# Cross-attention in fp32: where the image parts of V stand in TensorE's order, and how one Q product is cut up

### Which function is being tuned?

```python
text, ip_h = encoder_hidden_states[:, :69], encoder_hidden_states[:, 69:]
q = split_heads(hidden_states @ w_q)
k, v = split_heads(text @ w_k), split_heads(text @ w_v)
out_text = merge_heads(sdpa(q, k, v))
k_ip, v_ip = split_heads(ip_h @ w_k_ip), split_heads(ip_h @ w_v_ip)
out_ip = merge_heads(sdpa(q, k_ip, v_ip, mask=mask_ip))   # boxes on a 64 x 32 grid
out = (out_text + out_ip) @ w_out + b_out + hidden_states
```

### Which lines change?

Q of unit 1 is made in pieces of nine, three and three matmuls instead of seven, four and four. For V of groups 0 and 1, the image part moves to the end of the step before, right behind K's image part; ScalarE's copy of it moves along, behind the copy of K's image part. In steps 1 and 2 the fold then stands directly behind V's text part, and Q is made in pieces of five and ten instead of four, five and six. Two waits are added so that bank 6 and the copied piece stay in order. V of groups 2 to 4 is made as before.

```diff
--- before.py
+++ after.py
@@ -468,7 +468,7 @@
                 if c <= KD:
                     if c + AHEAD_K < KD:
                         copy_k(c + AHEAD_K)
-                    if c > 0:
+                    if c > 2:
                         copy_v_part(c - 1)
                     if c > 2:
                         o_high(c - 2)
@@ -487,6 +487,7 @@
                             high(job)
                     if c + AHEAD_K + 1 < KD:
                         copy_k_part(c + AHEAD_K + 1)
+                        copy_v_part(c)
                 else:
                     o_high(c - 2)
                     if exists(c + AHEAD_S):
@@ -781,10 +782,14 @@
                 pe.wait_ge(wv_loaded[V_SLOT[g]], 16 * (V_ROUND[g] + 1))
                 if g >= 1:
                     pe.wait_ge(v_copied, g)
+                if g < 2:
+                    pe.wait_ge(v_part_copied, g + 1)
                 text_part(v_place, wv_raw[:, V_SLOT[g], :, :])
 
             def v_image(g):
                 pe.wait_ge(wvi_loaded[V_SLOT[g]], 16 * (V_ROUND[g] + 1))
+                if g >= 1:
+                    pe.wait_ge(v_copied, g)
                 image_part(V_BANK, wvi_raw[:, V_SLOT[g], :, :], v_part_made)
 
             def v_fold(g):
@@ -802,15 +807,15 @@
                 for n in range(WARM):
                     nc.tensor.matmul(ps[:, WARM_BANK, 0:P], q[:, 0, 0:P], q[:, 0, 0:P], start=True, stop=True)
                 make_q(0, whole)
-                make_q(1, whole[0:7])
+                make_q(1, whole[0:9])
                 pe.wait_ge(ctx_loaded, 16)
                 k_image(0)
                 for half in range(2):
                     k_text(0, range(KC // 2 * half, KC // 2 * half + KC // 2))
                 k_fold(0)
-                make_q(1, whole[7:11])
+                make_q(1, whole[9:12])
                 make_scores(0)
-                make_q(1, whole[11:15])
+                make_q(1, whole[12:15])
                 k_text(1)
                 k_image(1)
                 k_text(2)
@@ -826,9 +831,13 @@
                     k_fold(c + AHEAD_K)
                 if c == 0:
                     make_q(c + AHEAD_Q, whole)
+                elif c < 3:
+                    v_text(c - 1)
+                    v_fold(c - 1)
+                    make_q(c + AHEAD_Q, whole[0:5])
+                    v_turn(c - 1)
+                    make_q(c + AHEAD_Q, whole[5:15])
                 else:
-                    if c < 3:
-                        v_text(c - 1)
                     v_image(c - 1)
                     make_q(c + AHEAD_Q, whole[0:4])
                     v_fold(c - 1)
@@ -840,6 +849,7 @@
                 if c < 2:
                     k_text(c + AHEAD_K + 1)
                     k_image(c + AHEAD_K + 1)
+                    v_image(c)
                 elif c < KD:
                     v_text(c)
 
```

### What does the profiler show before the change?

How to read it: one execution, slowest core, us unless ns; L and a number is a source line. 1 busy time by engine, 2 the same in 40 slices (tenths; PEclk the granted TensorE clock), 3 DMA queues, 4 the chain that set the end, 5 groups by cost and what they waited for, 6 DMA issues and landing times.

```text
span 396.2 us, 10790 instructions
## 1 busy us (share of the span) xinstructions
PE 391.4 (99%) x4452; PEld 291.4 (74%) x4452; DVE 338.4 (85%) x459; ACT 129.5 (33%) x196; POOL 154.0 (39%) x127
## 2 busy tenths in 40 slices
PE   8999999999999999999999999999999999999996
PEld 7788787777777677777777677777777677776775
DVE  5589788989998999999999999999999998999523
ACT  6245343544324322333223322333223322232100
POOL 0143643595425722562226532462226532222200
PEclk9999999999999999999999999999999999999999
DMA  8999964675548644764467454664467544444565
GB/s 292 409 325 311 268 183 117 203 206 169 179 140 240 173 138 129 216 191 133 132 190 218 130 140 134 225 177 125 124 214 201 133 134 127 138 148 121 147 170 216
DMA packets 42993, 72.96 MB, mean 184 GB/s; under 512 B 10560, under 2 KB 10688, under 8 KB 42944
## 3 DMA queue, kind: packets, MB, share of 16 engines
q1 hardware_dynamic: 37824, 67.02, 55.1%
q10 hardware_dynamic: 5120, 5.25, 5.3%
HBM read 35.53 MB, written 10.49 MB: 116 GB/s over the span
## 4 chain that ended last, share of the span: by engine, by line
PE 93%; DMA 2%; SPq 2%; DVE 2%; issue 0%
PE ps L658 67%; PE ps L709 10%; PE ps L695 9%; PE ps L748 5%; DMA wki_raw<-in_w_k_ip 2%; PE ps L754 1%; SPq L265 1%; SPq L285 1%; DMA prob_k<-prob_t 1%; DVE prob_t L554 0%; DVE text_max L518 0%; PE ps L777 0%; DVE prob L524 0%; PE ps L797 0%; SPq L247 0%
## 5 line engine op out<-in xcount | busy, mean ns | idle before, releaser
L364 POOL TENSOR_TENSOR prob<-prob,rden 128x1104 f32<-128x1104 f32 x40 | 82.2, 2055 | 197.5 <-DVE rden L547 197.5
L554 DVE STREAM_TRANSPOSE prob_t<-prob 128x1536 f32<-128x1536 f32 x40 | 70.7, 1766 | 0.4 <-POOL prob L366 0.4
L405 ACT ACTIVATE prob<-prob 128x1232 f32<-128x1232 f32 x40 | 50.0, 1249 | 59.4 <-DVE prob L535 59.4
L518 DVE TENSOR_REDUCE text_max<-ps 128x16 f32<-128x1104 f32 x40 | 52.1, 1302 | 15.6 <-PE ps L695 15.1
L658 PEld LDWEIGHTS ps<-x_hi,wq_hi 128*128 128x128 f32 x200 | 34.6, 188 | 32.8 <-issue 27.8
L658 PE MATMUL ps<-x_hi,wq_hi 128*128 128x512 f32 x200 | 58.7, 416 | 0.0
L448 ACT ACTIVATE o_hi<-ps 128x512 fp32r<-128x512 f32 x40 | 23.6, 591 | 100.1 <-PE ps L709 96.5
L658 PE MATMUL ps<-o_hi,wo_hi 128*128 128x512 f32 x200 | 55.8, 392 | 0.0
L658 PE MATMUL ps<-o_hi,wo_lo 128*128 128x512 f32 x200 | 55.1, 389 | 0.0
L658 PE MATMUL ps<-o_lo,wo_hi 128*128 128x512 f32 x200 | 55.1, 389 | 0.0
L658 PE MATMUL ps<-x_hi,wq_lo 128*128 128x512 f32 x200 | 54.1, 393 | 0.0
(11 more groups left out here) (58 smaller groups left out, 341.3 us busy)
## 6 DMA issues: line engine op xcount, KB each, us to landing
prob_k<-prob_t SPq DMA_DIRECT2D x320, 64.0 KB
stage<-in_x SPq DMA_DIRECT2D x40, 256.0 KB, 3.7
res<-in_x SPq DMA_DIRECT2D x35, 256.0 KB
out_tiles<-res SPq DMA_DIRECT2D x35, 256.0 KB, 2.3
prob_k<-prob_t ACTq DMA_DIRECT2D x160, 32.0 KB
wki_raw<-in_w_k_ip SPq DMA_DIRECT2D x5, 512.0 KB, 6.6
wv_raw<-in_w_v SPq DMA_DIRECT2D x5, 512.0 KB, 5.6
wvi_raw<-in_w_v_ip SPq DMA_DIRECT2D x5, 512.0 KB, 7.5
```

The lines of the kernel that those rows point to most:

```text
L364: nc.gpsimd.tensor_tensor(e[:, :, 0:TEXT], e[:, :, 0:TEXT], rden[:, par, 0, :].unsqueeze(2).to_broadcast([P, QT * HG, TEXT]), ALU.mult)
L405: nc.scalar.activation(prob[:, c % 2, :, 0:TOKENS], prob[:, c % 2, :, 0:TOKENS], ACT.Exp).then_inc(exp_done, 1)
L518: nc.vector.tensor_reduce(text_max[:, par, :, :], s[:, :, :, 0:TEXT], AX_X, ALU.max).then_inc(text_max_done, 1)
L554: nc.vector.transpose(prob_t[:, c % 2, :, :, :].rearrange("p k n r -> p n k r"), prob[:, c % 2, :, :].rearrange("p n (k r) -> p n k r", r= ...
```

### How fast was the old version?

| what | value |
|---|---|
| time, median of 3 runs | 398.84 us (398.68 to 399.76) |
| profiled execution, own time | 397.95 us |
| its span | 396.2 us |
| TensorE (PE) busy | 391.4 us, 99% of the span |
| VectorE (DVE) busy | 338.4 us, 85% |
| ScalarE (ACT) busy | 129.5 us, 33% |
| GpSimd (POOL) busy | 154.0 us, 39% |
| chain that ended last | PE 93%, DMA 2%, SP's queue 2%, DVE 2% |
| granted TensorE clock | 1.0 |
| TensorE's listed waits in the whole span | 1.0 us for the first memset, 0.3 us for the first image weights of K (`wki_raw`) |

### What was predicted before the run?

TensorE, busy 99% of the span, was taken to bound the kernel. Savings of 0.4 us (Q of unit 1) and 0.2 us (V's folds) made 0.6 us off 398.84, given as 398.3 us, range 397.5 to 398.9.

### Faster or slower?

The kernel needs nearly the same time, 0.35% less.

The changed kernel took 397.74 us (median of 9 runs, 397.02 to 399.74), the kernel before 398.85 us (median of 9, 398.49 to 400.08). The ratio is 0.9965, with a 95% interval of 0.9951 to 0.9979: 0.35% faster, 0.8 to 2.0 us. The forecast was 398.3 us, 0.5 us faster.

What follows compares the result with a forecast made beforehand.

Steps and rivals of the forecast that it cites:

- its own sum of 0.6 us: Whole kernel: 0.4 us from Q of unit 1 plus 0.2 us from V's fold, off 398.84 us.
- the pieces of Q: Q of unit 1: two more matmuls fill 0.44 us of slack ahead of K's image part, saving about 0.42 us.
- The step that failed: V's image part of groups 0 and 1: same work behind another image part, no extra cost, counted as 0.
- The other half of the forecast for V: V's fold of groups 0 and 1: 0.23 us between pieces of Q, 0.14 behind a text part; about 0.2 saved.
- The price of 0.14 us for a fold behind a text part: Taken from K's fold right behind a text part, against 0.23 us for V's fold between pieces of Q.
- the slack of 0.44: TensorE ahead of K's image part: Q matmuls issued by about 11.07 us, image part began at 11.51, released by its weights.
- No wait for the copy of K: Behind K's fold: the three-matmul piece ends near 15.05 us, K's copy is done by 14.70, so no wait.
- That it would reach the end: Most of the gain lies ahead of the steady stage, where TensorE hardly waits, so it should reach the kernel's end.
- The feared lateness of V's image weights and of ScalarE's copies: Either comes too late in its new place; TensorE waits a microsecond or two, about 400.2 us; slower by over 0.3%: 0.06.

### Why the prediction missed the size of the gain

**The forecast.** 398.3 us, 0.5 us faster than 398.84, and most likely within 0.3%. Measured were 397.74 us and a ratio of 0.9965 (0.9951 to 0.9979). The direction was right and the time lay inside the range of 397.5 to 398.9. But the gain was two to three times the forecast one: 1.1 us by the medians, 1.4 us by the ratio, and 1.04 us by two stretches of the traces. The median stayed above 397.64, the line for 0.3%; the ratio, with 0.35%, passed it. The forecast time was also rounded towards the small side: its own sum of 0.6 us gives 398.2, not 398.3.

**The main cause.** In what follows, a text part is the eight blocks of matmuls that make K or V of one column group for the text tokens, an image part those for the image tokens, and the fold is the small matmul that adds the image part up. V's image part of groups 0 and 1 now follows K's image part, so TensorE changes the shape of its array two times fewer in each of two steps. Before, a step went 128*128 (K's text), 128*32 (K's image), 32*64 (scores), 128*128 (fold, V's text), 128*32 (V's image), 128*128 (Q): five changes. Now both image parts stand together: three changes. (V's transposes, 128*77, count with 128*128: in the trace after, their weights are loaded 0.22 us ahead, at 34.73 for 34.95.) With V's new order alone, the kernel took 398.13 us beside 399.26 us of the kernel before. The stretch around the two steps, from the last five matmuls of Q of unit 2 to the first matmul on the probabilities, took 21.13 us instead of 21.82: 0.69 us for four changes, some 0.17 us each on average. The counter-test put V's image part between Q and K's text part, earlier still, but with five changes again: the stretch took 21.89 us, and the kernel 399.26 us, so the gain was gone. (0.10 us of this return is a slower group of scores, which may be chance.) The trace shows what differs in the weight loads. Behind a text part, Q's first weights were loaded 0.07 us before the text part's loads had ended, and an image part's only 0.14 us after it; the text part took 1.87 us to the next start in the one case and 2.06 in the other. The Trainium skill states in "TensorEngine Tiling (Array Packing)", section Key Properties: "Changing tiling mode (not just tile) drains the TensorE". The traces agree that such a change costs time: an image part took 0.46 us with another image part behind it, and 0.57 us with a text part or scores behind it. The rest of the gain, 0.3 to 0.4 us, came from the pieces of Q.

**The step that failed: "The image part is the same work in either place, and behind another image part it should cost no more; I count 0."** The term put at nothing is most of the gain. The work is the same, and its neighbours aren't. It was priced by its own instructions and not by the rows on both sides of it. In the first of the two steps the rows add up as follows: K's image part 0.57 to 0.46 us, V's image part 0.57 to 0.55, and V's text part 2.06 to 1.87 when Q follows it in place of an image part. That is 0.32 us. Measured from K's image part to the next text part, with V's image part alone moved, the step went from 8.32 to 7.99 us: 0.33 us. The trace of before held a hint: TensorE's weight loads stood idle for 0.20 us in front of the scores behind K's image part, and again in front of Q behind V's.

**The other half of the forecast for V: 0.09 us saved for each of two folds moved right behind V's text part.** It measured zero. With the image part moved and the fold left between pieces of Q, the stretch took 21.14 us; with the fold moved as well it took 21.13. The price of 0.14 us for a fold behind a text part was read from the fold's row alone, and the text part ahead of it is 0.09 us longer with a fold behind it (1.96 against 1.87 us). So the forecast for V was right neither in its mechanism nor in its size: 0.2 us from the fold, where 0.65 to 0.69 us were measured, from the image parts. That the total came within the range is not to the credit of this step.

**The pieces of Q: 0.42 us forecast, 0.3 to 0.4 measured.** Nine, three and three matmuls in place of seven, four and four: two more of them fill the time in which TensorE waited for K's image weights. This mechanism was right. The stretch from the start of Q of unit 1 to K's second text part took 7.39 us in the trace after and 7.40 us with the pieces changed alone. With the old pieces it took 7.78 us in the trace of before and 7.69 to 7.76 us in three others. The forecast's own figures give 0.44 us, not 0.42: 0.46 us for two matmuls less the 0.02 us by which they exceed the slack of 0.44. K's image part in fact began 0.08 us later (2.14 us behind the start of Q, for 2.06): behind Q, it too stands at a change of shape, and the last four matmuls of Q took 1.00 us to its start, where four at 0.23 us are 0.92. No wait for the copy of K appeared behind the shorter second piece, as forecast: in the trace after, the copy of K ended at 15.47 us (15.17 and 0.30), and the scores began at 15.85.

**That it would reach the end.** It did, by the ratio of the times and in the one pair of traces. TensorE was ahead by 0.34 us at 48 us in the trace, despite a start of Q of unit 1 that was 0.70 us later, and by about 0.5 us at the end. The feared lateness of V's image weights and of ScalarE's copies, which would have made the kernel slower (400.2 us), didn't come about: no wait of TensorE for either is in the trace after.

**What stays open.** The times can't tell how large each part's gain is: the ratio was 0.9985 (0.9963 to 1.0008) for the pieces alone, which leaves room for none, and 0.9971 (0.9950 to 0.9993) for V alone, which doesn't, and the two intervals overlap. The split rests on the stretches of the traces, one execution of each kernel. Around V's steps they repeat within 0.03 us (21.82 and 21.81 us where V's order is that of before, 21.16, 21.13 and 21.14 where the two image parts stand together); for the pieces of Q they repeat within 0.09 us. Behind the stretches, single executions differ by waits that stand at other places: 0.37 us for a copy of Q at 93 us with the pieces changed alone, 0.43 us for `prob_k` at 52 us with V's image part alone moved, 0.67 us for it at 53 us in the counter-test. Whether the order of the groups has a part in these waits isn't shown. Nor is the price of each kind of change of shape: 0.17 us is the mean of the four that went. Why the arrival of X's first blocks varies (Q of unit 1 began between 9.45 and 10.31 us over six profiled executions) was not tried.

### What carries over to other kernels?

Where TensorE bounds a kernel, write its order down by the shape of array that each group uses, and count the changes: in this kernel the four that went were worth about 0.17 us each, and moving a group beside its like saved more (0.65 us) than filling a wait did (0.3 to 0.4 us). When a group is moved, take the price from the starts of its neighbours on both sides, in the old place and in the new, not from the group's own row; a saving in one row may stand as a cost in the row ahead. And for changes of less than half a per cent, measure a stretch between two fixed groups in the trace, since the start of the kernel alone moves by as much as the gain.

### What did the runs show of the hardware?

- At a change of array shape the next weights weren't loaded ahead. Same shape: the first load began 0.02 to 0.24 us ahead of its matmul (0.10 for V's image part behind K's, 0.23 for K's text part behind Q, 0.02 for Q behind V's text part), between 0.09 us before and 0.05 us after the end of the loads in front. Other shape: at most 0.01 us ahead, after a gap of 0.08 us (fold behind scores), 0.14 us (image part behind text), 0.20 us (scores, Q or text behind an image part) or 0.35 us (image part behind Q).
- A text part of the same eight blocks, from its start to the next group's, took 1.87 us (fold ahead, Q behind), 1.96 (fold on both sides), 1.97 (Q ahead, image part behind), 2.06 (fold ahead, image part behind) or 2.08 us (image parts on both sides).
